# A two-layer perceiver on one core: self-attention scores by halves of the array, and four reorderings

## What was changed

Layer 0's self-attention scores are computed with one 64-column stationary operand for each of the two sequences, each writing its own 64 partitions, where before each of two 128-column operands added to all 128; both masks are written first. In the first step the queries are taken ahead of the bias's weights, and the dot with the bias runs behind the second score tile, in another bank. ScalarE copies layer 1's transposed weights ahead of the step's exponentials. Four waits of TensorE move from ahead of the carried pieces and the average (`average4`) to behind them.

```diff
--- before.py
+++ after.py
@@ -798,6 +798,8 @@
                 averages5(t - 2)
             if t and n == 4:
                 keys5(t - 1)
+            if t and n == 7:
+                transposed5(t - 1)
             exponentials4(q)
             if n % 4 == 2 and b + 1 < B:
                 context_columns(b + 1)
@@ -812,8 +814,6 @@
                 weights2(T - 1)
             if t and n == 5:
                 exponentials5(t - 1)
-            if t and n == 7:
-                transposed5(t - 1)
 
             if t == 0 and n == 0:
                 compressed(T - 1, TP[0])
@@ -945,11 +945,11 @@
         m.then_inc(k.v1_bias, 1)
         dve.wait_ge(own.sem, own.n)
 
-    def query_dot_bias(t):
+    def query_dot_bias(t, bank_=QP):
         dve.wait_ge(k.p1_qbk, t + 1)
-        ps = QP[0:S, 0:2 * BT * M1].rearrange("p (b m h) -> p b m h", b=BT, h=2)
+        ps = bank_[0:S, 0:2 * BT * M1].rearrange("p (b m h) -> p b m h", b=BT, h=2)
         if t == 0:
-            dve.tensor_copy(k.bqk1[:, :, :], QP[:, 2 * P:2 * P + 2 * M1].rearrange("p (m h) -> p m h", h=2)
+            dve.tensor_copy(k.bqk1[:, :, :], bank_[:, 2 * P:2 * P + 2 * M1].rearrange("p (m h) -> p m h", h=2)
                             ).then_inc(own.sem, 1)
             dve.wait_ge(own.sem, own.next())
         for h in range(2):
@@ -1233,10 +1233,10 @@
     latents_rows(0)
     latents(0)
     dve.wait_ge(k.d_wq1, 5 * 16)
+    queries(0)
+    query_low(0)
     bias_weights()
-    queries(0)
-    query_dot_bias(0)
-    query_low(0)
+    query_dot_bias(0, U)
     for half in range(2):
         context_stats(0, half)
     peak(0, 0)
@@ -1787,14 +1787,14 @@
                               start=True, stop=True)
         m.then_inc(k.p1_proj, 1)
 
-    def query_dot_bias(t):
+    def query_dot_bias(t, ps=QP):
         pe.wait_ge(k.v1_xT, t + 1)
         if t == 0:
             pe.wait_ge(k.v1_bias, 1)
-            pe.matmul(QP[:, 2 * P:2 * P + 2 * M1], k.ones[:, :], k.bqbk1[:, :, :], start=True, stop=True)
+            pe.matmul(ps[:, 2 * P:2 * P + 2 * M1], k.ones[:, :], k.bqbk1[:, :, :], start=True, stop=True)
         for b in range(BT):
             for kk in range(KD):
-                m = pe.matmul(QP[0:S, 2 * b * M1:2 * (b + 1) * M1], k.xT1[:, kk, b * S:(b + 1) * S], k.wqbk1[:, kk, :],
+                m = pe.matmul(ps[0:S, 2 * b * M1:2 * (b + 1) * M1], k.xT1[:, kk, b * S:(b + 1) * S], k.wqbk1[:, kk, :],
                               start=kk == 0, stop=kk == KD - 1)
         m.then_inc(k.p1_qbk, 1)
 
@@ -1893,9 +1893,11 @@
         pe.wait_ge(k.g2_km, 2 * t + 2)
         for c in range(2):
             mask_scores(TP[c], k.mask[:, :], 8)
+
+        for c in range(2):
             for b in range(BT):
-                m = pe.matmul(TP[c], k.qz2[:, c, b * S:b * S + P], k.km2[t][:, c, b, :, :], start=False,
-                              stop=b == BT - 1)
+                m = pe.matmul(TP[c][b * S:(b + 1) * S, :], k.qz2[:, c, 2 * b * S:(2 * b + 1) * S], k.km2[t][:, c, b, :, :],
+                              start=False, stop=True)
         m.then_inc(k.p2_S, 1)
 
     def transposed2(t):
@@ -1943,9 +1945,7 @@
 
     latents(0)
     queries(0)
-    query_dot_bias(0)
     pe.wait_ge(k.d_wk1, 16)
-    pe.wait_ge(k.v1_qbk, 1)
     project(0)
     scores(0, 0)
     pe.wait_ge(k.d_w1, 3 * 16)
@@ -1953,6 +1953,8 @@
         for n in range(8):
             q = 8 * t + n
             scores(q, 1)
+            if q == 0:
+                query_dot_bias(0, U)
 
             if t and n == 2:
                 pe.wait_ge(k.a2_c, t)
@@ -2273,8 +2275,6 @@
                 keys4(q + 1, 0)
                 keys4(q + 1, 1)
 
-            if t >= 2 and n == 0:
-                pe.wait_ge(k.a5_gelu, t - 1)
             if t == 0 and n == 1:
                 pe.wait_ge(k.a2_cc, T)
                 pe.wait_ge(k.v2_v, T)
@@ -2282,14 +2282,8 @@
                 pe.wait_ge(k.a3_sq, T)
             if t >= 2 and n == 1:
                 pe.wait_ge(k.v5_x, t - 1)
-            if t == 0 and n == 3:
-                pe.wait_ge(k.v2_sub, T)
             if t and n == 4:
                 pe.wait_ge(k.a5_qkv, 3 * t - 1)
-            if t == 0 and n == 5:
-                pe.wait_ge(k.v2_oT, T)
-            if t and n == 5:
-                pe.wait_ge(k.v5_sub, t)
             if t == 0 and n == 7:
                 pe.wait_ge(k.v2_x, T)
             if t and n == 7:
@@ -2314,6 +2308,14 @@
             if q >= 2:
                 average4(q // 2 - 1, n % 2)
 
+            if t >= 2 and n == 0:
+                pe.wait_ge(k.a5_gelu, t - 1)
+            if t == 0 and n == 3:
+                pe.wait_ge(k.v2_sub, T)
+            if t == 0 and n == 5:
+                pe.wait_ge(k.v2_oT, T)
+            if t and n == 5:
+                pe.wait_ge(k.v5_sub, t)
             if t == 0 and n == 0:
                 pe.wait_ge(k.a2_c, T)
                 pe.wait_ge(k.v2_rot, T)
```

## The program it belongs to

```python
# layer 0, cross-attention: 16 heads of 64, with biases
q = jnp.einsum('bsd,dhe->bshe', inputs_q, Wq) + bq
k = jnp.einsum('bsd,dhe->bshe', inputs_kv, Wk) + bk
weights = jax.nn.softmax(jnp.einsum('bqhd,bkhd->bhqk', q / 8, k), axis=-1)
# layer 0, self-attention: 16 heads of 16, causal
scores = jnp.einsum('bhqd,bhkd->bhqk', q, k) * scale
scores = jnp.where(causal[None, None], -jnp.inf, scores)
attn = jax.nn.softmax(scores, axis=-1)
# layer 1, self-attention: 16 heads of 64
raw_attn = jnp.einsum('bshe,bthe->bsth', Q, K * inv_sqrt_d)
A = jnp.einsum('bsth,bthe->bshe', jax.nn.softmax(raw_attn, axis=2), V)
```

## Baseline

| what | value |
|---|---|
| time, median of 3 runs | 2225.53 us (2221.14 to 2226.8) |
| the profiled execution: its time, its span | 2228.78 us, 2227.5 us |
| mean granted TensorE clock | 0.988 |
| TensorE matmuls busy | 2117.4 us (95%) |
| TensorE weight loads busy | 1783.8 us (80%) |
| VectorE busy | 1567.6 us (70%) |
| ScalarE busy | 866.7 us (39%) |
| GpSimd busy | 602.3 us (27%) |
| chain that ended last | PE 78%, DVE 12%, ACT 5%, issue 4% |

### Profiler output for the unedited kernel

How to read it: one execution, slowest core, us unless ns; L and a number is a source line. 1 busy time by engine, 2 the same in 40 slices (tenths; PEclk the granted TensorE clock), 3 DMA queues, 4 the chain that set the end, 5 groups by cost and what they waited for, 6 DMA issues and landing times.

```text
span 2227.5 us, 38102 instructions
## 1 busy us (share of the span) xinstructions
PE 2117.4 (95%) x15104; PEld 1783.8 (80%) x15104; DVE 1567.6 (70%) x3214; ACT 866.7 (39%) x1709; POOL 602.3 (27%) x508
## 2 busy tenths in 40 slices
PE   6999999999999999999987989999999999999899
PEld 5998888888888898888875767777777777777778
DVE  6876667666677676776857787777877787867442
ACT  2334344343343433434424343434343434343320
POOL 5332224322243132431223232222222222220000
PEclk8999999999999999999999999999999999999999
DMA  7100011010110101100323122222222222221243
GB/s 227 39 27 32 20 39 39 20 39 20 39 39 20 38 21 39 33 26 20 98 62 115 57 62 66 76 76 75 65 74 65 77 76 77 76 77 39 87 136 129
DMA packets 95792, 135.88 MB, mean 61 GB/s; under 512 B 7361, under 2 KB 81025, under 8 KB 95617
## 3 DMA queue, kind: packets, MB, share of 16 engines
q1 hardware_dynamic: 95040, 132.91, 19.2%
q10 hardware_dynamic: 576, 0.54, 0.1%
HBM read 132.26 MB, written 1.18 MB: 60 GB/s over the span
## 4 chain that ended last, share of the span: by engine, by line
PE 78%; DVE 12%; ACT 5%; issue 4%; DVEq 0%; ACTq 0%
PE bank L1812 15%; PE bank L1839 15%; PE bank L2140 7%; PE bank L1822 5%; PE bank L2083 5%; PE bank L2101 4%; PE bank L2167 3%; PE bank L1785 3%; PE bank L2119 2%; DVE kcs L1360 1%; PE bank L1858 1%; PE bank L1851 1%; PE bank L2210 1%; PE bank L2444 1%; PE bank L2462 1%
## 5 line engine op out<-in xcount | busy, mean ns | idle before, releaser
L589 ACT ACTIVATE probT_high<-bank 128x512 fp32r<-128x512 f32 x256 | 139.2, 596 | 452.4 <-PE bank L1822 452.4
L1839 PE MATMUL bank<-probT_high,ctx_high 128*128 128x256 f32 x1024 | 295.8, 289 | 1.9 <-DVE probT_low L982 1.9
L1839 PE MATMUL bank<-probT_high,ctx_low 128*128 128x256 f32 x1024 | 288.2, 281 | 0.0
L1839 PE MATMUL bank<-probT_low,ctx_high 128*128 128x256 f32 x1024 | 288.1, 281 | 0.0
L447 POOL TENSOR_TENSOR ctx_high<-ctx_raw,ones 128x512 fp32r<-128x512 f32 x64 | 72.7, 1136 | 705.6 <-DVE stats_c L900 705.6
L2140 PE MATMUL bank<-probT,ctx_buf 128*128 128x256 f32 x1024 | 235.4, 383 | 10.8 <-DVE sm L1467 6.3
L2140 PEld LDWEIGHTS bank<-probT,ctx_buf 128*128 128x128 f32 x1024 | 193.7, 192 | 43.9 <-DVE sm L1467 9.3
L1812 PE MATMUL bank<-ctxT_high,qp_high 128*128 128x512 f32 x512 | 213.4, 417 | 5.2 <-DVE qp_low L928 5.2
L962 DVE TENSOR_REDUCE mx<-bank 128x1 f32<-128x1024 f32 x128 | 156.3, 1221 | 76.3 <-PE bank L1812 75.9
L514 POOL TENSOR_TENSOR ctxT_low<-xn,ctxT_high 128x512 fp32r<-128x512 f32 x64 | 80.1, 1284 | 463.2 <-ACT ctxT_high L690 463.2
L1812 PE MATMUL bank<-ctxT_high,qp_low 128*128 128x512 f32 x512 | 201.9, 394 | 0.0
(11 more groups left out here) (335 smaller groups left out, 4522.5 us busy)
## 6 DMA issues: line engine op xcount, KB each, us to landing
ctxT_raw<-in_ctx_T SPq DMA_DIRECT2D x16, 1024.0 KB, 5.1
ctx_raw<-in_ctx SPq DMA_DIRECT2D x16, 1024.0 KB, 5.5
xn<-in_ctx_T SPq DMA_DIRECT2D x16, 1024.0 KB, 5.1
big<-stats_rows SPq DMA_DIRECT2D x64, 256.0 KB, 6.0
ctx_buf<-in_ctx SPq DMA_DIRECT2D x16, 1024.0 KB, 5.5
big<-in_L_attn_Wq SPq DMA_DIRECT2D x8, 1024.0 KB, 5.1
big<-in_L_ffn_W SPq DMA_DIRECT2D x8, 1024.0 KB, 7.6
big<-in_L_attn_Wpost SPq DMA_DIRECT2D x7, 1024.0 KB, 5.5
```

Source lines behind the costliest of these rows:

```text
L589: act.activation(k.probT1[0][:, hf * 4:(hf + 1) * 4, pr * P:(pr + 1) * P], TP[hf].rearrange("p (c q) -> p c q", c=4), ACT.Copy).then_inc(k ...
L1839: m = pe.matmul(U[:, kk * 2 * P:(kk + 1) * 2 * P], k.ctx_hl[b][a][:, c, kk * P:(kk + 1) * P], k.probT1[p][:, c, :], start=c == 0 and a + p ...
```

## Forecast, written ahead of the run

The prediction took TensorE, busy for 95% of the span, to bound the kernel nearly throughout. Its terms summed as 2225.5 - 12 - 1.5 + 3 = 2215 us, range 2208 to 2222 us.

## On the chip

Run time went down by 1.0%.

| kernel | median | runs | ratio of the runs to those of before | 95% interval |
|---|---|---|---|---|
| before | 2225.94 us | 4 (2221.14 to 2226.8) | | |
| changed | 2202.32 us | 4 (2198.03 to 2206.16) | 0.9898 | 0.9875 to 0.9921 |

The account below looks back on a forecast made before the run.

Parts of the forecast that it names:

- The copy: ScalarE's copy put ahead of the exponential: claimed to fill idle time of ScalarE, gain nothing.
- The halves: Layer 0 self-attention scores: two 64-column products cost one, 1.7 us less a block, 13.7 us in eight, 12 us kept.
- The sign that the forecast went by: Value products: 16 records of 64 columns take 0.69 us, not about 0.86 us one after another, so they overlap.
- The moved waits: TensorE's 6.3 us wait for the subtraction, moved behind the average: mostly waits for probabilities instead, 1.5 us less.
- The start: First step, queries ahead of the bias's weights: first low part some 4 us earlier, first transposes about 3 us later.
- The rival for a slower kernel: Half-array products run one after the other with double weight loads, reordered start costs 3 us or more: 2230 us; chance 0.05.

## Review

### Why the prediction was right or wrong

The forecast was 10.5 us less, and 23.6 us less were measured. The main cause is two parts of the change of about equal worth. ScalarE's copy of layer 1's transposed weights, moved ahead of the exponentials, took 15.2 us off when it was made alone (ratio 0.9941, interval 0.9920 to 0.9961), and without it the rest of the change took 2217.3 us instead of 2202.3 us. By the timelines it is worth 2.0 us at each of six tile ends and 2.2 us at the seventh, 14.2 us. The self-attention scores by halves of the array took 14.4 us off alone (0.9944, 0.9924 to 0.9963). The reordered start and the four moved waits gave nothing.

- **The copy was priced at nothing. This is the step that failed.** The prediction said that the copy ahead of the exponential fills idle time of ScalarE, and so gains nothing. It looked at the engine that does the copy, and not at who waits for its end. TensorE's program waits for the end of the copy ahead of the next tile's query products, and so TensorE stood idle for 1.78 us at each of six tile ends and for 4.52 us at the seventh. The list of waits had these 10.7 and 4.5 us, marked "issue", with no releaser; the prediction passed over them. The timeline showed the copy ending 0.1 us before TensorE went on. With the copy moved alone the six idle times were gone and the seventh was half as long. The wait itself could perhaps stand later: the query products write another bank than the one that ScalarE's copy reads, and no run tried to do them first. The Trainium skill says, in "Perfetto Trace Analysis", section "Per-instruction lifecycle: what the profiler-reported window actually captures", that time an instruction spends waiting for a semaphore lies outside its profiled window. By that, a wait has to be read from what lies around it. This trace agrees: nothing in it marks the 1.78 us as a wait for ScalarE, and only the order in the program and the copy's end do.
- **The halves: right, and about the right size.** The forecast was 12 us, from a pair of half-width products costing one. By the timeline a block takes 1.4 us less, not 1.7 us, thus 9.8 us in the seven blocks of the first half and some 11 us in all; the timed 14.4 us has an interval of 8 to 17 us. The sign that the forecast went by was weak: 16 products of 64 columns took 0.69 us, between the 0.86 us of one after another and the 0.43 us of pairs that cost one. Here the pairs do cost little more than one: the eight half-width records take 1.87 us up to the next product, and four times 0.43 us would be 1.72 us. The two masks and the step to the half-width products take 0.53 us, where two masks at 0.21 us would take 0.42 us. The Trainium skill says in "TensorEngine Tiling (Array Packing)", section "Key Properties", that a change of the tiling mode drains TensorE; the 0.3 us a block that are missing from 1.7 us are in line with it, though no run isolated the two changes of shape.
- **The moved waits: the mechanism was right, the sum a little too good.** The wait for VectorE's subtraction moved behind the average. The forecast was 1.5 us less, since TensorE would wait for VectorE's probabilities instead. Exactly that showed: 6.3 us of waiting for the subtraction went, and the wait for the probabilities grew from 12.5 to 21.4 us. What wasn't foreseen is that the two short idle times become one of 1.5 us, behind which TensorE's clock can fall to half. With the waits moved alone the kernel was 10 us slower (1.0047, 1.0033 to 1.0060), for the granted clock fell from 2.4 to 1.2 GHz behind six of seven such gaps, at 1.6 us each. In the changed kernel it fell behind two of seven. With the waits alone put back, the changed kernel took 2200.3 us against 2202.3 us, no difference that was measured.
- **The start: right in kind, too large.** The forecast was first transposes 3 us later, since the bias's weights, 7.8 us of VectorE, then stand behind a time in which VectorE idles. With the start reordered alone they came 0.7 us later, and the kernel took the same time (1.0002, 0.9988 to 1.0015). VectorE did idle 3.7 us longer ahead of its first maximum. But the bias's weights took 5.0 us in the new order, not 7.8 us: the product of the two bias rows took 0.33 us where it had taken 2.17 us, and the products with the key bias 2.35 us where they had taken 3.27 us. The sum by the old durations could not show this, and why they took longer in the old order stays open.
- **The rival for a slower kernel**, halves that run one after the other, fell: eight records, each of 592 ns or more, take 1.87 us.

With 15 us for the copy in place of 0, the forecast sum of 2215 us would have been 2200 us, and the changed kernel took 2202.3 us. That these come so close is partly luck: the 1.5 us of the moved waits weren't gained and the 3 us of the start weren't lost, and the two misses offset each other.

### What to carry to other kernels

An idle time that the profile marks "issue" isn't free time of the engine: look up which semaphore the program waits for there, what ends just before the engine goes on, and whether the work behind the wait needs it at all. A short operation of a lightly loaded engine is worth the wait of whoever needs its result, so put it ahead of a long one that isn't ready yet. And before a wait is moved to a later place, check what stands behind it: where another wait takes its place, nothing is gained, and short idle times that join to a longer one may cost the clock.

### What the runs showed of the hardware that was not expected

Behind idle times of TensorE of 1.5 us, the granted clock of the profiled executions fell from 2.4 to 1.2 GHz in six of seven places with the four moved waits alone, in two of seven in the changed kernel, and in two of seven in the changed kernel with the copy put back; the work just before and after the gap is the same in all three. Behind the idle times of 1.78 us at the six tile ends it never fell, in any of the five profiled kernels that had them. So the length of a gap doesn't decide it alone. The moments at which the gaps come differ between these kernels: mostly 116.0 us apart with the moved waits alone, 112.3 us in the changed kernel and 114.3 us with the copy put back. No run was made that shifts them by themselves: what decides stays open. A fall behind such a gap lasted about 3.4 us and cost 1.6 us.

The passage between the halves of the kernel varied too. Its long gap, marked issue, was 4.3 us before, 3.8 us in the changed kernel and 3.1 us in the changed kernel with the waits put back. In the first two the granted clock was 1.2 GHz for 6.8 us at this gap, in the third for 3.4 us, and the products behind it ran slower meanwhile. This is worth 3 to 5 us from one profiled kernel to another, between the starts of the first and the second tile behind the passage. It may be one reason why the halves and the copy, which should take 11 and 14.2 us off by their own stretches, were timed with intervals of about 9 us.
